# A Mamba block beside a feed-forward block: another spread of the feed-forward tiles over the loop, and another place for a unit's last operations

### What does this kernel compute?

```python
xn = layernorm(x)                                   # x: (2, 1024, 1024), float32
# state-space branch, D_IN = 2048 channels, N = 16 states
proj = xn @ W_in.T; u, gate = proj[..., :2048], proj[..., 2048:]
u = silu(causal_conv4(u) + conv_b)
ts, Bm, Cm = rms(split(u @ W_x.T, [64, 16, 16]))
dt = softplus(ts @ W_dt.T + b_dt)
state_t = state_{t-1} * exp(dt * A) + (dt * u) * Bm    # per channel and state
y = (sum_n(state * Cm) + u * D) * silu(gate)
s = y @ W_out.T
# feed-forward branch, 1024 -> 4096 -> 1024
g = silu(gelu(xn @ inter_w + inter_b) @ output_w + output_b)
out = x + s * g
```

### Which lines change?

The number of feed-forward tiles of each step is taken from a table. Feed-forward tiles are numbered through all chunks, so that a half-chunk may take tiles of the chunk before or after its own. The list of a step puts `g` or `out` tiles where a first-layer group turns into a second-layer one, and the points at which ScalarE empties the banks are worked out anew. The load of the input of chunk c+2 moves from SyncE's queue, where it stood after a wait for products of step 5, to ScalarE's queue in step 6. The product of the squares' mean for B, C and dt moves from the fourth tile of its step to the sixth. In `scan_rest`, `finish(U - 1)` stands after `scan(U, 1, 1)` and no longer before it.

```diff
-def ffn_tiles(h):
-    if h // 2 == NCH - 1:
-        return [4] * NI
-    return [2] * 6 + [4] * 2 if h % 2 == 0 else [6] * 6 + [4] * 2
+FFN = [[3, 3, 3, 4, 3, 3, 4, 5],
+       [6, 5, 6, 5, 6, 6, 2, 3],
+       [2, 1, 2, 2, 2, 1, 4, 4],
+       [6, 6, 6, 6, 5, 6, 2, 2],
+       [2, 2, 2, 1, 2, 2, 4, 3],
+       [6, 6, 5, 6, 6, 5, 4, 4],
+       [3, 3, 3, 4, 3, 3, 5, 5],
+       [6, 5, 5, 6, 5, 5, 6, 5]]
...
 def step_tiles(h, i):
...
-    if c == NCH - 1:
-        return f[:3] + g + f[3:] + out if half == 0 and i < 6 else f + out
+    turns = [n for n in range(1, len(f)) if f[n][1] % 16 == 8]
+    if c == NCH - 1:
+        n = turns[0] if turns else 3
+        if half == 0 and i < 6:
+            return f[:n] + g + f[n:] + out
+        return f[:n] + out + f[n:] if turns else f + out
     if half == 0:
         if i == 0:
             return g + x + f + out
-        return x + f[:1] + g + f[1:] + out if i < 6 else x + f + out
-    if i < 6:
-        n = {0: 4, 3: 2}.get(i, 3)
-        return f[:n] + out + f[n:]
-    return g + f + out
+        if i < 6:
+            n = turns[0] if turns else max(1, len(f) - 1)
+            return x + f[:n] + g + f[n:] + out
+        return f[:turns[0]] + x + f[turns[0]:] + out if turns else x + f + out
+    if i >= 6:
+        return g + f + out
+    return f[:turns[0]] + out + f[turns[0]:] if turns else f + out
...
 def evictions(h, i):
...
+    tiles = [tile for tile in step_tiles(h, i) if tile != ("out", 0)]
+    points = [[1, 2, 2, 3, 3, 4, 4, 4, 4][n] for n in range(len(tiles))]
+    for n, (kind, k) in enumerate(tiles):
+        if kind == "f" and k % 16 == 7:
+            points[n] = [1, 1, 2, 2, 3, 3, 4, 4, 4][n]
+        if kind == "g" and h % 2 == 0 and i > 0:
+            points[n] = 3
...
-                    if half == 1 and i == 5:
-                        sp.wait_ge(product_done, max(done((h, i, kind, k)) for kind, k in step_tiles(h, i) if kind == "f"))
-                        if c + 2 < NCH:
-                            x_chunk(c + 2)
...
+                        if n == 5 and half == 1 and i == 0 and more:
+                            ssm_square_means(c + 1)
...
                     evict(h, i, 1)
+                    if ln_next and i == NI - 2:
+                        act.wait_ge(product_done, done(F_KEY[c * CHUNK_F + CHUNK_F - 9]))
+                        act.dma_start(xn[c % 2][:, :, :], xT[:, :, toks(c + 2)].rearrange("k p t -> p k t")).then_inc(x_in[c % 2], 16)
...
             def scan_rest(U):
                 drives(U, 1)
                 scan(U, 1, 0)
+                scan(U, 1, 1)
                 if U > 0:
                     finish(U - 1)
-                scan(U, 1, 1)
                 weigh(U, 1)
```

More of the change, by code:

```diff
@@ L51, with first_layer @@
 NPAR = C_EPS + 2
-def ffn_tiles(h):
-    if h // 2 == NCH - 1:
-        return [4] * NI
-    return [2] * 6 + [4] * 2 if h % 2 == 0 else [6] * 6 + [4] * 2
+FFN = [[3, 3, 3, 4, 3, 3, 4, 5],
[7 rows of a table added]
+CHUNK_F = 2 * FT
+assert sum(map(sum, FFN)) == NCH * CHUNK_F
+def first_layer(f):
+    return f % 16 < 8
 def step_tiles(h, i):
     c, half = h // 2, h % 2
-    f0 = sum(ffn_tiles(h)[:i]) + half * sum(ffn_tiles(h - 1))
-    f = [("f", f0 + n) for n in range(ffn_tiles(h)[i])]
+    f0 = sum(map(sum, FFN[:h])) + sum(FFN[h][:i])
+    f = [("f", f0 + n) for n in range(FFN[h][i])]
     x, g = [("x", k) for k in range(2)], [("g", k) for k in range(2)]
     out = [("out", k) for k in range(2)] if h > 0 else []
+    turns = [n for n in range(1, len(f)) if f[n][1] % 16 == 8]
     if c == NCH - 1:
-        return f[:3] + g + f[3:] + out if half == 0 and i < 6 else f + out
+        n = turns[0] if turns else 3
+        if half == 0 and i < 6:
+            return f[:n] + g + f[n:] + out
+        return f[:n] + out + f[n:] if turns else f + out
     if half == 0:
@@ L72, in step_tiles @@
             return g + x + f + out
-        return x + f[:1] + g + f[1:] + out if i < 6 else x + f + out
-    if i < 6:
-        n = {0: 4, 3: 2}.get(i, 3)
-        return f[:n] + out + f[n:]
-    return g + f + out
-def evictions(h, i):
[L82 to L95, removed]
+        if i < 6:
[5 more added lines that the diff above has]
+    return f[:turns[0]] + out + f[turns[0]:] if turns else f + out
+def evictions(h, i):
+    tiles = [tile for tile in step_tiles(h, i) if tile != ("out", 0)]
[5 more added lines that the diff above has]
+            points[n] = 3
+        if kind in "gx" and h % 2 == 0 and i == 0 and h // 2 < NCH - 1:
+            points[n] = 1 if n == 0 else 2
+        if kind == "g" and h == NH - 2:
+            points[n] = 3
+        if kind == "x" or (h, i) == (NH - 1, NI - 1):
+            points[n] = min(points[n], 2 if kind == "x" else 3)
+    for n in range(len(tiles) - 1, 0, -1):
+        points[n - 1] = min(points[n - 1], points[n])
+    return {point: [(h, i, *tile) for tile, its in zip(tiles, points) if its == point] for point in (1, 2, 3, 4)}
 def step_before(h, i):
@@ L123 @@
         W_NO["last", j_, m_] = len(W_NO)
-F_KEY = {(key_[0] // 2, key_[3]): key_ for key_ in M_NO if key_[2:3] == ("f",)}
+F_KEY = {key_[3]: key_ for key_ in M_NO if key_[2:3] == ("f",)}
+assert all(F_KEY[c_ * CHUNK_F + CHUNK_F - 9][:2] < (2 * c_ + 1, 6) for c_ in range(NCH - 2))
+assert all(F_KEY[c_ * CHUNK_F][0] >= 2 * c_ - 1 + (c_ > 1) for c_ in range(NCH))
+assert all(F_KEY[c_ * CHUNK_F + CHUNK_F - 1][0] < 2 * c_ + 3 for c_ in range(NCH - 1))
 G_NO = {}
@@ L134 @@
             for key_ in leaving(h_, i_, point_):
-                if (key_[2] == "f" and key_[3] % 16 >= 8) or (key_[2] == "out" and key_[0] < NH - 1):
+                if (key_[2] == "f" and not first_layer(key_[3])) or (key_[2] == "out" and key_[0] < NH - 1):
                     G_NO[key_] = len(G_NO)
@@ L383, in _ @@
                         elif kind == "f":
-                            src = (w_1 if k % 16 < 8 else w_2)[k // 16 * GRP + k % 8]
+                            src = (w_1 if first_layer(k) else w_2)[k % CHUNK_F // 16 * GRP + k % 8]
                         else:
@@ L392, in _ @@
                                 scan_unit(unit_no(h, i, 2))
-                    if half == 1 and i == 5:
-                        sp.wait_ge(product_done, max(done((h, i, kind, k)) for kind, k in step_tiles(h, i) if kind == "f"))
-                        if c + 2 < NCH:
-                            x_chunk(c + 2)
-                        elif c == NCH - 1:
-                            sp.dma_start(resid[:, :, :], xT[:, :, toks(c)].rearrange("k p t -> p k t")).then_inc(resid_in, 16)
+            sp.wait_ge(product_done, done(F_KEY[NCH * CHUNK_F - 9]))
+            sp.dma_start(resid[:, :, :], xT[:, :, toks(NCH - 1)].rearrange("k p t -> p k t")).then_inc(resid_in, 16)
             for j in range(2):
@@ L517, in _ @@
                             bank_product(key, xn[gate_job(h, i)[0] % 2])
-                        elif kind == "f" and k % 16 < 8:
-                            bank_product(key, xn[c % 2])
+                        elif kind == "f" and first_layer(k):
+                            pe.wait_ge(xn_ready, k // CHUNK_F + 1)
+                            bank_product(key, xn[k // CHUNK_F % 2])
                         elif kind == "f":
-                            pe.wait_ge(h_full, c * 8 + k // 16 * 2 + 2)
+                            pe.wait_ge(h_full, k // 16 * 2 + 2)
                             bank_product(key, hid)
@@ L534, in _ @@
                             ssm_close(c + 1)
[L535 to L539, removed]
+                        if n == 3 and half == 0 and ssm_job(h, i):
+                            ssm_products(*ssm_job(h, i))
+                        if n == 5 and half == 1 and i == 0 and more:
+                            ssm_square_means(c + 1)
                         if n == 3 and dt_job(h, i):
@@ L650, in hidden_tile @@
             def hidden_tile(key):
-                n = key[3] // 16 * GRP + key[3] % 8
+                n = key[3] % CHUNK_F // 16 * GRP + key[3] % 8
                 act.wait_ge(product_done, done(key))
@@ L657, in hidden_tile @@
                     for row in range(4):
-                        other = F_KEY[key[0] // 2, key[3] - row]
+                        other = F_KEY[key[3] - row]
                         act.wait_ge(evacuated[bank(other)], turn(other) + 1)
@@ L689, in evict @@
                         out_tile(key)
-                    elif k % 16 < 8:
+                    elif first_layer(k):
                         hidden_tile(key)
@@ L1039, in store_staged @@
                         pool.wait_ge(evacuated[bank(key)], turn(key) + 1)
-                        if f < 16:
-                            pool.dma_start(g_d[f % 8, :, toks(h0 // 2)], stage[:, n % NG]).then_inc(staged_out[n % NG], 16)
+                        if f % CHUNK_F < 16:
+                            pool.dma_start(g_d[f % 8, :, toks(f // CHUNK_F)], stage[:, n % NG]).then_inc(staged_out[n % NG], 16)
                         else:
```

(4 more changed lines are left out.)

### What does the profiler show before the change?

How to read it: one execution, slowest core, us unless ns; L and a number is a source line. 1 busy time by engine, 2 the same in 40 slices (tenths; PEclk the granted TensorE clock), 3 DMA queues, 4 the chain that set the end, 5 groups by cost and what they waited for, 6 DMA issues and landing times.

```text
span 3494.0 us, 28214 instructions
## 1 busy us (share of the span) xinstructions
PE 3324.9 (95%) x8600; PEld 1633.4 (47%) x8600; DVE 3005.5 (86%) x2464; ACT 1905.0 (55%) x3668; POOL 554.8 (16%) x707
## 2 busy tenths in 40 slices
PE   8999899799899999999989999999999999997978
PEld 3334344354345545554434545554444555544436
DVE  3259999889868999888977999989898898889995
ACT  2267664556656544456746655455775644444442
POOL 0001111112111111121212111112222111112221
PEclk9999999899999999999999999999999999998989
DMA  3256676888768777887868777789788877888887
GB/s 128 84 175 171 186 180 181 209 210 200 212 155 254 191 196 201 235 205 201 210 177 225 208 189 204 205 228 220 192 193 206 238 210 188 202 235 190 204 212 203
DMA packets 257814, 691.13 MB, mean 198 GB/s; under 512 B 34432, under 2 KB 89728, under 8 KB 253568
## 3 DMA queue, kind: packets, MB, share of 16 engines
q0 software_dynamic: 86896, 278.96, 40.4%
q1 hardware_dynamic: 147152, 341.16, 29.6%
q10 hardware_dynamic: 23616, 69.22, 5.5%
HBM read 389.35 MB, written 105.12 MB: 142 GB/s over the span
## 4 chain that ended last, share of the span: by engine, by line
PE 74%; DVE 13%; issue 7%; DMA 5%; ACT 1%; SPq 0%; DVEq 0%; POOL 0%; ACTq 0%; POOLq 0%
PE pm L418 60%; PE p_out L418 9%; DVE work L853 5%; DMA work<-work 3%; DVE work L842 3%; PE p_st L478 2%; PE p_ssm L465 1%; DVE work L861 1%; DMA wts<-in_w_g 1%; DVE ut L922 1%; DVE work L898 1%; ACT decay L586 0%; DVE yin L904 0%; PE p_ssm L441 0%; PE p_st L418 0%
## 5 line engine op out<-in xcount | busy, mean ns | idle before, releaser
L418 PE MATMUL pm<-xn,wts 128*128 128x512 f32 x4096 | 1802.5, 599 | 67.8 <-DMA wts<-in_w_g 42.0
L418 PEld LDWEIGHTS pm<-xn,wts 128*128 128x128 f32 x4096 | 782.3, 192 | 1060.4 <-issue 1051.5
L853 DVE TENSOR_TENSOR_SCAN work<-decay,work 128x1028 f32<-128x1028 f32 x512 | 1162.4, 2291 | 24.7 <-ACT decay L586 15.8
L586 ACT ACTIVATE decay<-unit,aneg 128x256 f32<-128x256 f32 x2048 | 865.3, 496 | 303.7 <-DVE work L853 300.6
L418 PE MATMUL pm<-hid,wts 128*128 128x512 f32 x2048 | 900.6, 598 | 50.9 <-ACT hid L660 48.1
L418 PEld LDWEIGHTS pm<-hid,wts 128*128 128x128 f32 x2048 | 391.2, 192 | 544.8 <-issue 494.0
L861 DVE TENSOR_TENSOR work<-work,cbc 128x2048 f32<-128x2048 f32 x256 | 587.0, 2293 | 36.9 <-DMA cbc<-bc_d 10.3
L842 DVE TENSOR_TENSOR work<-bbc,dtu 128x2048 f32<-128x2048 f32 x256 | 585.8, 2288 | 5.0 <-DMA work<-work 0.6
L1020 POOL DMA_DIRECT2D work<-work x255 | 225.2, 883 | 1747.8 <-DVE carry L863 1723.6
L418 PE MATMUL p_out<-yin,wts 128*128 128x256 f32 x1824 | 410.6, 382 | 7.1 <-issue 7.1
L418 PEld LDWEIGHTS p_out<-yin,wts 128*128 128x128 f32 x1824 | 348.5, 192 | 88.8 <-issue 44.0
(11 more groups left out here) (102 smaller groups left out, 1698.6 us busy)
## 6 DMA issues: line engine op xcount, KB each, us to landing
work<-work POOLq DMA_DIRECT2D x382, 514.0 KB, 5.9
wts<-in_w SPq DMA_DIRECT2D x256, 512.0 KB, 4.7
wts<-in_w_o SPq DMA_DIRECT2D x128, 512.0 KB, 4.5
unit<-spill SPq DMA_DIRECT2D x128, 384.0 KB, 6.0
wts<-in_w_x SPq DMA_DIRECT2D x64, 512.0 KB, 4.4
wts<-in_w_g SPq DMA_DIRECT2D x64, 512.0 KB, 4.5
g_d<-stage POOLq DMA_DIRECT2D x128, 256.0 KB, 7.2
spill<-ut ACTq DMA_DIRECT2D x76, 256.0 KB, 2.6
```

What stands on the lines that cost most here:

```text
L418: mm = pe.matmul(out, lhsT=wts[:, n % NW, k], rhs=rhs[:, k], start=start and k == 0, stop=stop and k == 7)
L586: ins = act.activation(decay[:, block_no % 2, n, 1:], unit[:, U % NU, 0], ACT.Exp, scale=aneg[:, a:a + 1])
L853: dve.tensor_tensor_scan(flat, decay[:, n % 2].rearrange("p n t -> p (n t)"), flat, 0.0, ALU.mult, ALU.add).then_inc(decay_free, 1)
```

### How long did it take before?

| | us |
|---|---|
| median of three runs | 3491.71 (3488.3 to 3493.53) |
| profiled execution, its own time | 3496.26 |
| span of its trace | 3494.0 |
| TensorE busy | 3324.9 (95%) |
| VectorE busy | 3005.5 (86%) |
| ScalarE busy | 1905.0 (55%) |
| GpSimd busy | 554.8 (16%) |
| chain of work that ended last | TensorE 74%, VectorE 13%, issue 7%, DMA 5% |

### What did the forecast say?

TensorE and VectorE were taken to share the limit. From 3492 us: less 134 for tiles, plus 25 and 15 coming back at the ends, less 30 of waits, plus 25 for VectorE, giving 3393 us, range 3345 to 3440.

### Did it help?

Faster: a run takes 3.5% less time than it did.

The changed kernel takes 3370.22 us (3369.74 to 3371.24, four runs) against 3492.62 us (3488.3 to 3494.06) of the kernel before in the same comparison: ratio 0.9652, 95% interval 0.9635 to 0.9669, or 122.4 us less. The profiled executions have spans of 3494.0 and 3368.8 us.

A forecast was written before the change was run, and what follows sets the result against it.

The forecast's parts named there:

- VectorE as the new floor: Middle half-chunks: with only 25 us of VectorE slack in 400, VectorE becomes the limit, adding 25 us.
- Nineteen tiles at 7.0 us leave six half-chunks: Six half-chunks set by TensorE: moving nineteen feed-forward tiles of 7.0 us out of them saves 134 us.
- The waits of 42.0 and 48.1 us: TensorE's waits for gate weights and GELU: the moved input load and new tile order save 30 us of them.
- Eight tiles into the first half-chunk: First half-chunk: 56 us of added tiles meet 29 us of TensorE idle time, so about 25 us come back.
- Eleven tiles into the last: Last half-chunk: 77 us of added tiles meet 67 us idle, partly the tail's, so about 15 us come back.
- The later finish, counted as nothing: VectorE: the halves' sum gets 2.3 us more to land; matters only where VectorE leads, no term in the sum.
- The feared way to slower: Later finish delays carry-in and decays, costing VectorE a microsecond in each of 128 units: about 3520 us; slower 0.04.

### Why the prediction came out right, and which of its terms did not

Forecast were 3393 us, from 3345 to 3440; measured were 3370.2. The direction and the size held, with 122 us gained where about 99 were forecast. The split among the causes did not hold as well.

**The main cause.** TensorE's idle time fell by 102.2 us (169.1 to 66.9), and its busy time for the same products by 23.0 us (3324.9 to 3301.9); the spans differ by 125.2. Behind it stand three things. The load of the next input on another queue and the later finish, put alone into the kernel before, gave 48.8 us (3443.9). From there, the new numbers of feed-forward tiles together with the new order within a step gave 73.7 us (3370.2). Neither of these two does it alone: with the new counts and the old order the kernel took 3428.4 us, 15.5 less; with the old counts and the new order 3465.5 us, 21.6 more. So 80 us are owed to the pair. The points at which ScalarE empties the banks, the place of the squares' mean and the product that the load waits for are new in all three of these kernels and old in that of 3443.9 us; what they are worth by themselves was not tried.

**The sum came near because its errors cancel.** For the six middle half-chunks it had 134 us of tiles and 30 of waits, less 25 for VectorE as the new floor: 139 us, and 155 were measured. For the two ends it had 40 us coming back, and 30 came. Term by term it looks otherwise. The load and the finish alone took 49 us from the six (2465.4 to 2416.1), not 30; tiles and order took 106 (to 2310.4), where 134 less 25 makes 109.

**Nineteen tiles at 7.0 us leave six half-chunks, 134 us.** TensorE's busy time in the six fell by 122.5 us (2412.2 to 2289.7), and it started 279 matmuls fewer there, where nineteen tiles of 16 are 304. The difference is work that runs over from one half-chunk into the next, 42 matmuls from the first alone (below). So the price of a tile is right, and the reasoning behind the term was incomplete: a tile taken away gives its 7.0 us only if the tiles left can follow each other. With the old places of gate and output tiles, TensorE waited 64.5 us for GELU, eleven times; with the new places 1.0 us, once. The diff's order was taken as a detail of 30 us with the load; it is worth 58.2 us at the new counts.

**The waits of 42.0 and 48.1 us, 30 saved of both.** This is the term that was mis-sized. Moving the load alone cut the wait for gate weights from 42.0 to 7.5 us, that for the squares' mean from 17.8 to 11.7, and the time by 40.8 us, because SyncE issues in program order and its wait for products of step 5 stood ahead of all later weights. The 48.1 us of GELU waits were worth nothing yet: 40.9 of them lay in the last half-chunk, where VectorE led. Against the kernel with load and finish, the new order at the old counts cut the GELU waits from 46.4 to 10.8 us without a gain. They turned into a price only with the new counts. That VectorE led is seen in the old kernel's windows within that half-chunk (busy us of TensorE, its weight loads, VectorE, ScalarE and GpSimd, clock, DMA share, GB/s):

```profile
3130.00:3160.00 30.00, 30.00 (x82) 15.35 (x81) 29.31 (x24) 18.28 (x35) 5.47 (x7) 1.00 0.75 170
3160.00:3190.00 30.00, 11.99 (x29) 5.94 (x28) 29.38 (x24) 17.51 (x34) 4.39 (x5) 0.66 0.63 168
```

TensorE is idle for 18 of 30 us in the second row while VectorE keeps its 29.4.

What the move freed was the program order of SyncE, not bandwidth: the half-chunk of the third chunk in which SyncE waited for products and loaded nothing behind it became 7.9 us shorter as well. By the Trainium skill, "DMA: Bandwidth & Descriptors", section "Issuing engines are not separate DMA queues", transfers of all issuing engines run on the same 16 DMA engines. The landing times fit that, as they are no shorter from the other queue: the two loads took 13.3 and 11.0 us to land from SyncE's queue in the kernel before, and 17.4 and 13.5 us from ScalarE's in the changed one.

The load is also an example of a gain that hangs on the spread: put back on SyncE's queue in the changed kernel, it costs nothing (3371.4 us). There it waits for another product, the last of the first layer, and nothing waits in the third chunk; its 13.3 us more of waiting for gate weights stand against 9.3 us that TensorE no longer waits for the input. What of this is the earlier product and what the better-filled loop was not tried apart.

**Eight tiles into the first half-chunk, 25 us back.** It became 5.3 us longer. The 56 us of the eight tiles went elsewhere: TensorE's idle time in it fell by 22 us (48.9 to 26.5). Of the 128 matmuls of the eight tiles only 86 more were started before its last scan (1375 against 1289); the other 42, about 18 us, fell into the next half-chunk. What is left, some 10 us, fits the granted clock, 0.97 in the stretch of 400 us before, with gaps, and 1.00 after, without: the same products take less busy time. The later finish alone took 7 us off this half-chunk, since VectorE led it.

**Eleven tiles into the last, 15 us back.** Measured were 25 us, 8 in the half-chunk and 16 in the tail, as TensorE now ends after VectorE. The term counted the 67 us of idle time as room but for a share of the tail. The tail had only 3 of them; what was not filled lies in the half-chunk, where TensorE still waits 15.1 us for VectorE's last unit of the half-chunk before.

**The later finish, counted as nothing.** It gave 9.4 us in the kernel before, and the changed kernel without it took 3384.2 us, 13.9 more. VectorE's waits for the halves' sum were 48.0 us without it and 21.2 with it in the new spread, and VectorE also needs 0.21 us less for each unit (see below). The feared way to slower, a carry-in that holds back each of 128 units, did not come: ScalarE waits 46.7 us for the finish, but VectorE has a weighing, a product and a drive (5.0 us together) before it needs the carry. With the finish alone moved in the kernel before, 10.4 us of VectorE's idle time are put down to the carry-in, most of it where TensorE leads.

**VectorE as the new floor, 25 us.** The reason given was 25 us of slack in 400, read from one stretch and taken for all the middle half-chunks. That stretch lies nearly all in the third, and only the fifth was like it. By half-chunk from the second to the seventh, VectorE's idle time was 67, 26, 62, 25, 50 and 45 us, and is now 34, 6, 43, 7, 22 and 23. Where it is down to 6 us, TensorE is still idle for only 0.9 us, so in the six half-chunks the trace shows hardly any price of VectorE as the floor. It shows one in the last: the 15.1 us that TensorE waits for VectorE's last unit of the half-chunk before.

**What stays open.** Why the new order costs 21.6 us at the old counts. Against the kernel with load and finish, the fourth half-chunk is 8.5 us longer, and TensorE waits there 7.9 us for the next input, against 0.9. The last is 8 us longer, with 25.1 us of waits for weights against 6.4 and 16.4 us without a named release against 7.7, while the GELU waits are 35.6 us shorter. The order, the eviction points, the place of the squares' mean and the load's product were changed together there.

### What carries over to other kernels?

Balancing work between stages is worth the tile time per tile only if the order inside the fuller stage is made to follow; try both together, since each alone may look like nothing (15.5 us) or a loss (21.6 us) while the pair gives 73.7. Price a wait by the engine that leads where it falls: 41 us of waits taken from TensorE's own stretches gave 41 us back, 36 us taken where VectorE led gave none. A wait for a product does not belong in the middle of an in-order queue that feeds the engine making that product, with a transfer behind it or without. And take slack from each stretch by itself: the 25 us of one half-chunk stood beside 62 and 67 in its neighbours.

### What did the runs show of the hardware?

The same products cost TensorE less when it has no gaps: 3324.9 us of busy time at a mean granted clock of 0.976 before, 3301.9 us at 0.993 after, so 23.0 of the 125.2 us between the spans. In the window of the kernel before in which TensorE was busy for only 12 of 30 us the granted clock fell to 0.66 of 2.4 GHz; as 1.2 GHz is 0.50, it was at the lower level for part of that window. In the window just ahead, busy throughout, it was 1.00. The Trainium skill, "TensorE: Matmul & The Clock Gate", section "What's actually happening", says that the throttled clock is the default and activity releases it; this trace agrees.

On VectorE it matters what stands behind a scan. A second scan, which does not need the result of the first, starts 0.08 us before the record of the first ends, and so does the first add of a finish. The weighing, which waits for the scan just ahead of it, starts 0.10 us after that record's end. The timelines of VectorE (start, duration, operation) show it. In the kernel before the finish stands between the third and the fourth scan, and the weighing right behind a scan:

```profile
2098.01 2.30 DVE L853 TENSOR_TENSOR_SCAN work<-decay,work 128x1028 f32<-128x1028 f32 x1
2100.23 0.67 DVE L898 TENSOR_TENSOR work<-work 128x512 f32<-128x512 f32 x1
...
2102.25 2.29 DVE L853 TENSOR_TENSOR_SCAN work<-decay,work 128x1028 f32<-128x1028 f32 x1
2104.65 2.29 DVE L861 TENSOR_TENSOR work<-work,cbc 128x2048 f32<-128x2048 f32 x1
```

In the changed kernel the finish stands between the fourth scan and the weighing:

```profile
2107.56 4.49 DVE L875 TENSOR_TENSOR_SCAN work<-decay,work 128x1028 f32<-128x1028 f32 x2
2111.97 0.67 DVE L920 TENSOR_TENSOR work<-work 128x512 f32<-128x512 f32 x1
...
2114.00 2.29 DVE L883 TENSOR_TENSOR work<-work,cbc 128x2048 f32<-128x2048 f32 x1
```

From the start of the third scan to the weighing these are 6.64 and 6.44 us; the medians over the units, less waits, are 6.64 and 6.43. So the later finish saves VectorE 0.21 us in each of 128 units, 27 us in all, beside the waits. The busy time of the 512 scans fell by 13.0 us of it (1162.4 to 1149.4), in part because the overlap of two scans is counted once.
